# Decayed scores over whole 64-key blocks, in two score groups a unit, masked by predicated copy

## The diff under test

The decayed products of a unit are made over whole blocks of 64 keys, 16 matmuls of 64 columns instead of 32 matmuls over 32 keys. They are dealt to the banks as the plain scores are: head r goes to bank r // 2, and its two chunks to the two halves of the partitions. The plain scores and the first half of the decayed products now run in one group; the second half, with the halves of the partitions swapped, waits for the first. The unwanted upper part of each decayed block is now computed, and left out by a predicated copy into `AM`, which is cleared once at the start. The scale of the scores moves from the evacuation of the queries into the addition of the causal mask, and the factors sqrt(D) on the mask and on `KTok` go with it. `PW` shares the memory of `LG`.

```diff
@@ -145,8 +145,8 @@
 
 
         ident = sb("ident", [P, P])
-        causal = sb("causal", [P, C])
-        decay_mask = sb("decay_mask", [P, P])
+        causal = sb("causal", [P, 4 * C])
+        decay_mask = sb("decay_mask", [P, C])
         seg_start = sb("seg_start", [P, NS * PAD])
         upto = sb("upto", [P, TB], bf16)
         neg_half = sb("neg_half", [P, NT])
@@ -221,7 +220,7 @@
         top = sb("top", [P, NT, 8])
         RP = sb("RP", [P, NT, E])
         M = sb("M", [P, NT, E], bf16)
-        PW = sb("PW", [P, NT, E])
+        PW = LG
         CT = [sb(f"CT{i}", [E, TB], bf16) for i in range(2)]
         ends = sb("ends", [E, NBLK + 1])
         TG = sb("TG", [P, TB])
@@ -478,13 +477,13 @@
             link(nc.gpsimd.memset(causal[:, :], 0.0))
             for h in range(2):
                 link(nc.gpsimd.affine_select(out=causal[h * C:(h + 1) * C, :], in_=causal[h * C:(h + 1) * C, :],
-                                             compare_op=ALU.is_ge, fill=NEG, base=0, pattern=[[-1, C]],
+                                             compare_op=ALU.is_ge, fill=NEG, base=0, pattern=[[0, 4], [-1, C]],
                                              channel_multiplier=1))
-            link(nc.gpsimd.memset(decay_mask[:, :], math.sqrt(D)))
+            link(nc.gpsimd.memset(decay_mask[:, :], 1.0))
             for h in range(2):
                 link(nc.gpsimd.affine_select(out=decay_mask[h * C:(h + 1) * C, :],
                                              in_=decay_mask[h * C:(h + 1) * C, :], compare_op=ALU.is_gt,
-                                             fill=0.0, base=0, pattern=[[0, 2], [1, C]], channel_multiplier=-1))
+                                             fill=0.0, base=0, pattern=[[1, C]], channel_multiplier=-1))
             link(nc.gpsimd.memset(upto[:, :], 1.0))
             link(nc.gpsimd.affine_select(out=upto[:, 0:P], in_=upto[:, 0:P], compare_op=ALU.is_ge, fill=0.0,
                                          base=0, pattern=[[1, P]], channel_multiplier=-1))
@@ -625,17 +624,16 @@
                 kept = AL[:, :, :].rearrange("p c (s t) -> p (c s) t", t=PAD)[:, :, 1:PAD]
                 nc.scalar.activation(kept, kept, ACT.Copy, bias=0.55, scale=0.45).then_inc(al_ready.sem, 1)
 
-            def qk_evac(t, k, filled, ready, dst, bias, scale, names):
+            def qk_evac(t, k, filled, ready, dst, bias, names):
                 act.wait_ge(filled.sem, t.value(filled, k))
                 for m in (2 * k, 2 * k + 1):
                     nc.scalar.activation(dst[t.buf][:, m, :], bank_of(names[k])[:, (m % 2) * TB:(m % 2 + 1) * TB],
-                                         ACT.Identity, bias=bias[:, m:m + 1], scale=scale).then_inc(ready.sem, 1)
+                                         ACT.Identity, bias=bias[:, m:m + 1], scale=1.0).then_inc(ready.sem, 1)
 
             def ktok_evac(t, k):
                 act.wait_ge(ktok_filled.sem, t.value(ktok_filled, k))
                 act.wait_ge(dk_filled.sem, t.value(dk_filled, back=1))
-                nc.scalar.activation(KTok[:, k, :], bank_of(f"KTok{k}")[:, :], ACT.Copy,
-                                     scale=math.sqrt(D)).then_inc(ktok_ready.sem, 1)
+                nc.scalar.activation(KTok[:, k, :], bank_of(f"KTok{k}")[:, :], ACT.Copy).then_inc(ktok_ready.sem, 1)
 
             def exp(t, u):
                 b = u % 2
@@ -946,19 +943,15 @@
                 tile, half = divmod(u, 2)
                 q, k, qd, kd = QT[t.buf], KT[t.buf], QD, KD
 
-                def inter(rs):
+                def inter(turned):
 
                     for gl in range(2):
-                        for cc in range(2):
-                            at = (2 * tile + cc) * C
-                            for kh in range(2):
-                                for r in rs:
-                                    rows, g = slice(D * r, D * r + D), 2 * half + gl
-                                    part = C * cc + HC * kh
-                                    col = A_COLS.start + (2 * (r // 2) + gl) * C
-                                    last = nc.tensor.matmul(sa[part:part + HC, r % 2, col + HC * kh:col + C],
-                                                            kd[rows, g, at + HC * kh:at + HC * kh + HC],
-                                                            qd[rows, g, at + HC * kh:at + C], start=True, stop=True)
+                        for r in range(4):
+                            cc = (r + turned) % 2
+                            rows, g, at = slice(D * r, D * r + D), 2 * half + gl, (2 * tile + cc) * C
+                            col = A_COLS.start + (2 * gl + r % 2) * C
+                            last = nc.tensor.matmul(sa[C * cc:C * cc + C, r // 2, col:col + C], kd[rows, g, at:at + C],
+                                                    qd[rows, g, at:at + C], start=True, stop=True)
                     return last
 
                 def intra():
@@ -980,11 +973,11 @@
                     pe.wait_ge(xl_ready.sem, t.next().value(xl_ready, 0))
                 pe.wait_ge(a_masked.sem, t.value(a_masked, u - 1))
                 apart(pe, pe_apart)
-                inter((0, 1)).then_inc(a_first.sem, 1)
                 intra()
+                inter(0).then_inc(a_first.sem, 1)
                 pe.wait_ge(a_first.sem, t.value(a_first, u))
                 apart(pe, pe_apart)
-                inter((2, 3)).then_inc(scored.sem, 1)
+                inter(1).then_inc(scored.sem, 1)
 
             def turn_probs(t, u):
                 pe.wait_ge(p_ready.sem, t.value(p_ready, u))
@@ -1387,19 +1380,18 @@
                     dve.wait_ge(pt_filled.sem, t.value(pt_filled, u - 2))
                 else:
                     dve.wait_ge(pt_filled.sem, t.value(pt_filled, back=1))
-                mask = causal[:, :].unsqueeze(1).unsqueeze(1).to_broadcast([P, 2, 4, C])
-                link(v.tensor_tensor(PR[b][:, :, :].rearrange("p (x n) k -> p x n k", x=2),
-                                     sa[:, :, S_COLS].rearrange("p x (n k) -> p x n k", k=C), mask, ALU.add))
+                link(v.scalar_tensor_tensor(PR[b][:, :, :].rearrange("p (y n) k -> p y (n k)", y=2), sa[:, :, S_COLS], SCALE,
+                                            causal[:, :].unsqueeze(1).to_broadcast([P, 2, 4 * C]), ALU.mult, ALU.add))
                 v.tensor_reduce(MX[b][:, :], PR[b][:, :, :], AX.X, ALU.max, negate=True).then_inc(max_ready.sem, 1)
 
             def decay_part(t, u):
 
                 b = u % 2
                 dve.wait_ge(scored.sem, t.value(scored, u))
-                later = decay_mask[:, 0:C].unsqueeze(1).unsqueeze(1).to_broadcast([P, 2, 4, C])
-                v.tensor_tensor(AM[b][:, :, :].rearrange("p n (x k) -> p x n k", x=2),
-                                sa[:, :, A_COLS].rearrange("p x (n k) -> p x n k", k=C), later,
-                                ALU.mult).then_inc(a_masked.sem, 1)
+                later = decay_mask[:, :].bitcast(mybir.dt.uint32).unsqueeze(1).unsqueeze(1).to_broadcast([P, 2, 4, C])
+                apart(dve, dve_apart)
+                v.copy_predicated(AM[b][:, :, :].rearrange("p (y g) (x k) -> p y (g x) k", y=2, x=2), later,
+                                  sa[:, :, A_COLS].rearrange("p y (n k) -> p y n k", k=C)).then_inc(a_masked.sem, 1)
 
             def softmax_b(t, u):
 
@@ -1516,7 +1508,8 @@
                 v.tensor_tensor(X2[:, k, :], bank_of(f"DN{k}")[:, :], X2[:, k, :], ALU.add).then_inc(out_ready.sem, 1)
 
 
-            v.memset(sa[:, :, :], 0.0)
+            for i in range(2):
+                v.memset(AM[i][:, :, :], 0.0)
             v.memset(ends[:, :], 0.0)
             v.memset(S[:, :, :], 0.0).then_inc(consts_done, 1)
             dve.wait_ge(consts_done, 1)
```

More of the change, by code:

```diff
@@ L162, in phase_tokens @@
         bq4 = sb("bq4", [P, KC])
-        bq4s = sb("bq4s", [P, KC])
         bk4 = sb("bk4", [P, KC])
@@ L712, in gate2_high @@
                 nc.scalar.mul(b2h[:, :], b2[:, :], 0.5).then_inc(biases_scaled, 1)
-                nc.scalar.mul(bq4s[:, :], bq4[:, :], SCALE).then_inc(biases_scaled, 1)
-                act.wait_ge(biases_scaled, 3)
+                act.wait_ge(biases_scaled, 2)
             def q_evac(t, k):
-                qk_evac(t, k, q_filled, q_ready, QT, bq4s, SCALE, ("Qa", "Qb"))
+                qk_evac(t, k, q_filled, q_ready, QT, bq4, ("Qa", "Qb"))
             def k_evac(t, k):
-                qk_evac(t, k, k_filled, k_ready, KT, bk4, 1.0, ("Ka", "Kb"))
+                qk_evac(t, k, k_filled, k_ready, KT, bk4, ("Ka", "Kb"))
             def step(t):
```

## The program it belongs to

```python
DIM, H, C = (512, 16, 64); D = DIM // H            # x: (2, 8192, 512)
q, k, v = (proj(Wq, bq), proj(Wk, bk), proj(Wv, bv))
alpha = 0.9 * sigmoid(silu(x @ Wg1 + bg1) @ Wg2 + bg2) + 0.1
...
scores = einsum('bhncd,bhnkd->bhnck', qc, kc) / sqrt(D)
intra = softmax(where(causal, scores, -inf)) @ vc
def step(S, inp):
    q_t, k_t, v_t, a_t = inp
    inter_t = einsum('bhd,bhde->bhe', q_t, S)
    S = a_t[..., None] * S + k_t[..., None] * v_t[..., None, :]
    return (S, inter_t)
out = inter + intra
```

## The kernel as it stood

| what | value |
|---|---|
| median of 3 runs | 4227.54 us (4227.2 to 4229.65) |
| the profiled execution, its time | 4226.32 us |
| its span | 4224.6 us |
| TensorE (PE) busy | 4113.6 us, 97% |
| its weight loads (PEld) | 3700.4 us, 88% |
| VectorE (DVE) busy | 3527.0 us, 83% |
| ScalarE (ACT) busy | 2405.4 us, 57% |
| GpSimd (POOL) busy | 1345.3 us, 32% |

### One profiled run, no edit

One profiled execution on the slowest core, in us unless ns is written; L12 is line 12 of the kernel. 1 busy time (PEld: TensorE's weight loads), 2 busy tenths in 40 slices (PEclk: granted clock), 3 DMA queues, 4 the chain that ended last, 5 costly groups with the idle time before them and its releaser, 6 DMA issues. The chain is left out here.

```text
span 4224.6 us, 182108 instructions
## 1 busy us (share of the span) xinstructions
PE 4113.6 (97%) x73868; PEld 3700.4 (88%) x73868; DVE 3527.0 (83%) x7674; ACT 2405.4 (57%) x8027; POOL 1345.3 (32%) x1266
## 2 busy tenths in 40 slices
PE   7999999999999999999999999999999599999998
PEld 6888888888888888888888888888887499999998
DVE  6888888888888888888888888888887688888887
ACT  4555555555555555555555555555554266666665
POOL 2222222222222222222222222222222366666666
PEclk8999999999999999999999999999999799999999
DMA  2111111111111110111110011101110599999997
GB/s 74 35 34 39 35 34 34 40 34 35 39 34 34 34 40 34 34 39 35 34 39 34 34 34 36 39 34 34 40 34 29 179 265 269 266 268 267 270 268 186
DMA packets 195673, 357.23 MB, mean 85 GB/s; under 512 B 17856, under 2 KB 94016, under 8 KB 194992
## 3 DMA queue, kind: packets, MB, share of 16 engines
q1 hardware_dynamic: 161488, 268.55, 18.9%
q0 software_dynamic: 33632, 79.73, 8.4%
HBM read 242.95 MB, written 107.50 MB: 83 GB/s over the span
## 5 line engine op out<-in xcount | busy, mean ns | idle before, releaser
L520 POOL TENSOR_TENSOR RI<-PV,AL 128x512 f32<-128x512 f32 x64 | 78.4, 1225 | 2423.9 <-DVE PV L1347 2423.9
L644 ACT ACTIVATE PR<-PR,MX 128x64 f32<-128x64 f32 x2048 | 680.8, 337 | 0.0
L858 PE MATMUL bank<-XBh,wsguh 128*128 128x256 f32 x1536 | 443.4, 289 | 0.0
L2021 PE MATMUL ebank<-XH,WH 128*128 128x256 f32 x1536 | 431.0, 281 | 6.6 <-DVE XL L2103 6.6
L860 PE MATMUL bank<-XBh,wsgul 128*128 128x256 f32 x1536 | 430.9, 281 | 0.0
L859 PE MATMUL bank<-XBl,wsguh 128*128 128x256 f32 x1536 | 430.6, 280 | 0.0
L2021 PE MATMUL ebank<-XH,WL 128*128 128x256 f32 x1536 | 429.4, 280 | 0.0
L2021 PE MATMUL ebank<-XL,WH 128*128 128x256 f32 x1536 | 429.4, 280 | 0.0
L644 ACT ACTIVATION_READ_ACCUMULATOR PR<-PR,MX 128x1 f32 x2048 | 391.1, 191 | 0.0
L2096 DVE TENSOR_TENSOR WL<-WS,WH 128x768 fp32r<-128x768 f32 (+1 forms) x455 | 370.6, 839 | 16.2
L1958 ACT ACTIVATE WH<-WS 128x768 fp32r<-128x768 f32 (+1 forms) x455 | 325.2, 747 | 27.6 <-DMA WS<-in_L_ffn_w_down_dram 27.6
(11 more groups left out here) (232 smaller groups left out, 12926.5 us busy)
## 6 DMA issues: line engine op xcount, KB each, us to landing
WS<-in_L_ffn_w_gate_dram SPq DMA_DIRECT2D x65, 768.0 KB, 7.5
WS<-in_L_ffn_w_up_dram SPq DMA_DIRECT2D x65, 768.0 KB, 7.9
WS<-in_L_ffn_w_down_dram SPq DMA_DIRECT2D x65, 768.0 KB, 5.2
norm_rows<-XR SPq DMA_DIRECT2D x64, 576.0 KB, 3.5
X<-in_L_attn_x_dram SPq DMA_DIRECT2D x64, 512.0 KB, 3.7
out_dram<-X SPq DMA_DIRECT2D x64, 512.0 KB, 2.9
CR<-token_counts,count_at POOLq DMA_INDIRECT x136
XG<-norm_rows,row_at POOLq DMA_INDIRECT x132, 6.5
```

The lines of the kernel that those rows point to most:

```text
L520: nc.gpsimd.tensor_tensor(inverse[:, :, 0:half], PV[:, :, :], running[:, :, HC:half:-1], ALU.mult).then_inc(folded.sem, 1)
L644: ins = nc.scalar.activation(PR[b][:, j, :], PR[b][:, j, :], ACT.Exp, bias=MX[b][:, j:j + 1], scale=1.0, accum_out=SU[b][:, j:j + 1])
L858: nc.tensor.matmul(out, sh, mh, start=first, stop=False)
L2021: last = nc.tensor.matmul(bank[HID[m]][:, a * CAP:(a + 1) * CAP], w, x[odd][:, c, :], start=(c == 0 and i == 0), stop=(c == KC - 1 and i = ...
```

## Measured

Change in run time: +0.4%.

The changed kernel takes 4245.52 us (median of 6 runs, 4242.04 to 4246.71) where the kernel before takes 4228.31 us: a ratio of 1.004, interval 1.003 to 1.005, so 17 us slower. The profiled executions differ by 15.4 us of span (4240.0 against 4224.6).

A forecast was written before the change was run, and what follows sets the result against it. TensorE, busy 2395.24 of 2400 us, was taken to bound the token stage. A break of 0.29 to 0.34 us lengthens each unit by 0.02 to 0.07 us, times 256: 5 to 18 us; forecast 4233 us, range 4206 to 4256.

The forecast's parts named there:

- the 5 to 18 that the forecast added up for the units: Scoring units on TensorE: 1.38 to 1.43 us each instead of 1.36, 0.02 to 0.07 more, times 256.
- TensorE bounds the token stage: Token stage: TensorE is the limit, busy 2395.24 of 2400 us, while VectorE has 364 us free.
- VectorE's part: VectorE in the token stage: predicated copy equal to the product, one more semaphore instruction, scale in the mask addition free.
- a hidden wait turns into a bare one: Inner break of a unit: the second decayed half now waits for records issued just before it; estimated 0.29 to 0.34 us.
- The size of the break: Between the decayed halves on TensorE: 0.29 to 0.34 us, with break-even at about 0.27 us.
- The stand-in: VectorE's start after the last score, about 0.34 us after that score's start, taken for TensorE's wait on itself.
- not sooner: Strongest opposite case: TensorE sees its own semaphore at 0.20 us, unit 1.29 us, kernel 4210 us; chance of faster 0.32.
- the forecast's sum: One unit on TensorE: 0.71 us for 48 records, the break, 0.23 us for 16 records, a last 0.15 us.
- The price of the other records: Unit on TensorE: records follow one another at about 15 ns; 48 in a row take 0.71 us.
- VectorE's predicated copy: On VectorE: replaces a product of 0.68 us and is taken as equal, with one more semaphore instruction.

## Review

### Why the prediction was near, and where it failed

The main cause of the 17 us: after the change TensorE waits for the end of its own matmuls once in every unit, and that wait is bare. Two kernels that differ in this wait alone (in both, the second half of the decayed products repeats the first in place) took 4150.16 us without it and 4245.94 us with it, where the changed kernel itself took 4245.52 us. That is 0.374 us for each of 256 units. In the kernel before the plain scores stood between the two groups of decayed products, 0.62 us of work, and the semaphore had come when it was asked for. The change pays 34.5 us for longer units and 6 us elsewhere; about 19 us come back because stalls of TensorE's instruction supply, which the kernel before had, are gone. In the two profiled executions the stretches ahead of and behind these blocks were 6 us shorter as well, for a cause that is open.

- The forecast was slower, at 4233 us in a range of 4206 to 4256; 4245.5 us was measured. The 17 us lie in the 5 to 18 that the forecast added up for the units, but they are made up of other terms. That TensorE bounds the token stage, that VectorE's part (predicated copy, scale in the mask addition) is off the path, and that a hidden wait turns into a bare one, all held. With the score groups alone put back the kernel took 4232.34 us, 1.0007 of before (0.9998 to 1.0016).
- The size of the break was too small. It was estimated at 0.29 to 0.34 us from the time in which VectorE sees TensorE's last score (0.36 us by the records, at the median of 48 waits). The trace shows 0.40 us from the start of TensorE's last matmul to its next. The stand-in was wrong, and not only its size: in the changed kernel, after the same matmul, VectorE goes on after 0.27 us and TensorE after 0.40, so that the estimate came as near as it did by luck. TensorE answers its own semaphore later than VectorE does, not sooner. With 0.40 us in its place the forecast's sum gives a unit of 1.49 us. The unit grew from 1.362 to 1.497 us, 0.135 us instead of 0.02 to 0.07, and that is 34.5 us instead of 5 to 18.
- The price of the other records was right: a row of 48 at 15 to 16 ns, as the plain scores showed.
- A step was missing. The forecast read TensorE's 2395 busy of 2400 us as work throughout, so that only the length of a unit could move the time. In the kernel before, TensorE stood still for 0.30 us a block, 18.7 us in all, waiting for its next piece of instructions: every such stall over 0.2 us ends 1.2 to 1.6 us after a 16 KB piece has landed, and at the same place of its 256 instructions. The change takes 128 matmul records and as many weight loads out of a block, and these stalls fall to 0.1 us. In the kernel before without the second 32 keys of each block, which has as few instructions, they fell to 0.0 us; in the changed kernel without the wait they were 4.4 us, and with as many instructions as before added to it 9.0 us.
- A small term was missing too: matmuls elsewhere in the block take 0.10 us more a block, 6 us. It stays when the score groups alone are put back (0.09 us), so that it belongs to the rest of the change. Its cause is open.
- VectorE's predicated copy was taken as equal to the product that it replaces. It takes 736 ns where the product took 684, and it is off the path: in 2400 us of the token stage the profile shows no wait of TensorE for VectorE.

The forecast came near by luck: a loss that was set too low and a gain that was not seen partly cancel. Without the gain the kernel would have been some 36 us slower.

The Trainium skill, in "Runtime: NRT & Kernel Launch", section "Instruction fetch mechanics", says that instructions are refilled in blocks of 16 KiB, 256 instructions, and that crossing a boundary is mostly hidden. The trace agrees on the size (every packet of the instruction queue q8 has 16,384 bytes, and 256 instructions fewer in each of 64 blocks go with 64 packets fewer). On the hiding the measurement decides: in the kernel before it was not hidden, with 0.30 us a block of stalls at the boundaries of pieces; in the changed kernel it was, with 0.1 us in all.

The Trainium skill, in "TensorE: Matmul & The Clock Gate", "Step-by-step: what each phase is for", says that the sequencer does not wait for a matmul's results to drain, so that the drain of one overlaps the next. The trace agrees: records shown with 0.22 us start 15 ns apart on average, until a semaphore asks for the end of the last one; then 0.40 us pass.

### What to carry to other kernels

A wait of an engine for its own last instruction is priced by the start of that instruction and of the next, not by the idle time shown (0.40 us here, of which 0.18 showed). Fewer groups were no gain here, as the work that stood between the two ends of a semaphore moved ahead of both. Nor did another engine's answer to a semaphore stand in for TensorE's (0.27 us against 0.40). Compare a loop's median length part by part with its mean: where they differ and the releaser is "issue", look at the instruction queue, and count the engine's instructions: here the stalls that all ended at the same place of 256 were waits for instructions, and a change in the count of small matmuls moved time in places that it did not touch. And time what fewer matmuls save from the distance of groups: those on tiles that run side by side may have cost nothing.

### What was not expected of the hardware

- TensorE's answer to its own semaphore: 0.40 us from the start of the last 32 by 64 f32 matmul to the next, where VectorE took 0.27 us after the same matmul, and 0.374 us a unit by two runs that differ in it alone.
- Stalls of the instruction supply end 1.2 to 1.6 us after a piece has landed, not at its landing, and most show as "issue"; all 32 in the kernel before end at place 193 of TensorE's 256 instructions.
- Matmuls of 8 columns on 32 by 64 tiles cost 13 ns a record, those of 64 columns 15 to 16 ns; the second 32 keys of a block, on tiles of their own, cost 27 ns for 32 records.
- A predicated copy of 128x512 f32 from PSUM took 736 ns on VectorE, a product of the same shape 684 ns.
